# First four tiles of an eight-core layer: statistics interleaved, the bk load placed later, transposes and maxima reordered

**Profile.** One profiled execution on the slowest core, in us unless ns is written; L12 is line 12 of the kernel. 1 busy time (PEld: TensorE's weight loads), 2 busy tenths in 40 slices (PEclk: granted clock), 3 DMA queues, 4 the chain that ended last, 5 costly groups with the idle time before them and its releaser, 6 DMA issues.

```text
span 957.1 us, 13208 instructions; the slowest of 8 cores (955.2 to 957.1 us)
## 1 busy us (share of the span) xinstructions
PE 940.2 (98%) x4908; PEld 433.2 (45%) x4908; DVE 416.3 (43%) x617; ACT 327.8 (34%) x450; POOL 17.9 (2%) x29
## 2 busy tenths in 40 slices
PE   6999999999999999999999999999999999999998
PEld 4444444444444444444444444444444444444443
DVE  4555556655567117314711641471156117314611
ACT  2344444444364007304510630373045007304500
POOL 3010000000010000000000000000000000000000
PEclk9999999999999999999999999999999999999999
DMA  9969945545374130022012102800320130022011
GB/s 174 205 130 202 200 110 99 100 104 105 91 109 68 49 108 20 1 91 86 1 45 96 36 1 88 155 21 1 110 67 1 45 110 22 1 93 84 1 45 66
DMA packets 40334, 75.15 MB, mean 79 GB/s; under 512 B 19280, under 2 KB 19408, under 8 KB 40272
## 3 DMA queue, kind: packets, MB, share of 16 engines
q1 hardware_dynamic: 31600, 55.40, 19.9%
q0 software_dynamic: 8528, 18.88, 13.0%
q10 hardware_dynamic: 144, 0.03, 0.0%
HBM read 72.20 MB, written 16.78 MB: 93 GB/s over the span
## 4 chain that ended last, share of the span: by engine, by line
PE 96%; DMA 1%; DVE 1%; ACT 1%; issue 1%; POOL 0%; DVEq 0%; ACTq 0%; POOLq 0%
PE p L919 23%; PE p L706 23%; PE p L887 22%; PE p L859 12%; PE p L908 12%; PE p L878 1%; PE p L724 1%; DMA s_kvw<-wkt 1%; PE p L738 1%; PE p L698 1%; DMA s_wq<-x 1%; PE p L897 0%; ACT s_xnt L352 0%; ACT s_wo L366 0%; DVE s_msk L612 0%
## 5 line engine op out<-in xcount | busy, mean ns | idle before, releaser
L706 PE MATMUL p<-s_kvw,s_xnt 128*128 128x512 bf16 x1024 | 230.4, 381 | 4.7 <-DMA s_kvw<-wkt 2.7
L887 PE MATMUL p<-s_xnt,s_win 128*128 128x512 bf16 x1024 | 225.9, 379 | 1.4 <-DVE s_msk L612 1.4
L919 PE MATMUL p<-s_kvw,s_msk 128*128 128x512 bf16 x1024 | 226.4, 379 | 0.0
L641 DVE TENSOR_TENSOR s_x<-p,s_x 128x1024 f32<-128x1024 f32 x31 | 38.0, 1225 | 281.7 <-PE p L919 281.7
L887 PEld LDWEIGHTS p<-s_xnt,s_win 128*128 128x128 bf16 x1024 | 100.1, 98 | 122.5 <-issue 2.2
L919 PEld LDWEIGHTS p<-s_kvw,s_msk 128*128 128x128 bf16 x1024 | 100.2, 98 | 120.8
L418 ACT ACTIVATE s_phi<-p,s_bcol 128x512 bf16<-128x512 f32 x64 | 43.7, 683 | 321.2 <-PE p L859 321.2
L706 PEld LDWEIGHTS p<-s_kvw,s_xnt 128*128 128x128 bf16 x1024 | 98.6, 98 | 121.1 <-issue 8.5
L908 PE MATMUL p<-s_wo,s_phi 128*128 128x512 bf16 x512 | 115.9, 379 | 0.0
L859 PE MATMUL p<-s_xnt,s_wq 128*128 128x512 bf16 x512 | 114.6, 379 | 0.0
L908 PEld LDWEIGHTS p<-s_wo,s_phi 128*128 128x128 bf16 x512 | 50.1, 98 | 60.4
(11 more groups left out here) (85 smaller groups left out, 440.5 us busy)
## 6 DMA issues: line engine op xcount, KB each, us to landing
s_x<-x SPq DMA_DIRECT2D x60, 512.0 KB, 4.4
y<-s_x SPq DMA_DIRECT2D x31, 512.0 KB, 2.6
s_wo<-wot POOLq DMA_DIRECT2D x2, 2048.0 KB, 22.0
s_win<-wint POOLq DMA_DIRECT2D x1, 4096.0 KB, 67.7
s_kvw<-woutt POOLq DMA_DIRECT2D x1, 4096.0 KB, 31.0
s_wq<-x SPq DMA_DIRECT2D x4, 512.0 KB, 7.5
s_kvw<-wkt POOLq DMA_DIRECT2D x8, 256.0 KB, 10.6
s_kvw<-wvt POOLq DMA_DIRECT2D x8, 256.0 KB, 23.4
```

The source lines that it names most:

```text
L641: V.tensor_tensor(s_x[buf_x(s)], pp[slot], s_x[buf_x(s)], ALU.add).then_inc(v_y, 1)
L706: i = T.matmul(pp[slot][:, 512 * half:512 * (half + 1)], s_xnt[g][:, 512 * c + 128 * q:512 * c + 128 * (q + 1)], s_w[:, 1024 * c + 512 * h ...
L887: i = T.matmul(pp[slot][:, 512 * ab:512 * (ab + 1)], s_win[:, 2048 * c + c0:2048 * c + c0 + 128], s_xnt[g][:, 512 * c:512 * (c + 1)], star ...
L919: i = T.matmul(pp[slot][:, 512 * half:512 * (half + 1)], s_msk[:, 512 * n + 128 * i_:512 * n + 128 * (i_ + 1)], s_wout[:, 1024 * n + 512 * ...
```

**Timings so far.**

| | before |
|---|---|
| runs, us | 958.77, 958.67, 957.85 (median 958.67) |
| profiled execution, its own time | 958.19 us |
| its span, slowest core | 957.1 us (all cores 955.2 to 957.1) |
| TensorE matmul busy | 940.2 us, 98% |
| VectorE / ScalarE busy | 416.3 us, 43% / 327.8 us, 34% |
| chain that ended last | TensorE 96%, DMA 1%, VectorE 1%, ScalarE 1% |

**Reference program.**

```python
xn = layernorm(x)                       # x: 16 x 2048 x 1024, f32
q, k, v = xn@Wq.T+bq, xn@Wk.T+bk, xn@Wv.T+bv   # split into 16 heads of 64
q, k = phi(q), phi(k)                   # phi(z) = z + 1 if z > 0 else exp(z)
kv   = einsum('bhnd,bhnm->bhdm', k, v)
att  = einsum('bhnd,bhdm->bhnm', q, kv) / max(q . k_sum, EPS)
out  = x + att @ Wo.T + bo + tree_ffn(xn)   # 8 trees of depth 7: silu(W_in xn + b_in)
                                            # kept on one path, then W_out
```

**Patch.** Four moves, all in the handling of the first tiles. The load of `bk` waits for the seventh chunk of Wk instead of the fourth. VectorE takes the statistics of tile t+1 ahead of normalizing tile t, and the statistics and normalization of the fifth tile ahead of the four maxima; ScalarE's order follows, with the fifth tile's `rstd` between the second and third exponential. TensorE's warm-up is 54 and 14 transposes instead of 36 and 8, and the transposes of tiles 1 to 4 stand earlier among the chunk matmuls.

```diff
-        Y.wait_ge(d_wk[3], 16)
+        Y.wait_ge(d_wk[6], 16)
         Y.dma_start(out=s_bk1, in_=bass.AP(tensor=bk_d.tensor, offset=bk_d.offset,
...
-        for t in range(NF):
+        rstd(0)
+        for t in range(1, NF):
             rstd(t)
-            if t > 0:
-                copy_xt(t - 1, 2 * (t - 1))
+            copy_xt(t - 1, 2 * (t - 1))
         copy_xt(NF - 1, 2 * (NF - 1))
-        for t in range(NF):
-            exp_k(t)
+        exp_k(0)
+        exp_k(1)
         rstd(NF)
+        exp_k(2)
+        exp_k(3)
...
-        for t in range(NF):
+        ln_stats(0)
+        for t in range(1, NF):
             ln_stats(t)
-            ln_apply(t)
+            ln_apply(t - 1)
+        ln_apply(NF - 1)
...
         for t in range(NF):
             add_bk(t, t)
+        ln_stats(NF)
+        ln_apply(NF)
         for t in range(NF):
             max_k(t)
-        for t in (NF, NF + 1):
-            ln_stats(t)
-            ln_apply(t)
+        ln_stats(NF + 1)
+        ln_apply(NF + 1)
...
-        warm(36)
+        warm(54)
         transpose_xn(0, 0)
-        warm(8)
+        warm(14)
+        transpose_xn(1, 2)
         T.wait_ge(a_xt, 1)
         first(s_wk, d_wk, 0, (0,))
-        transpose_xn(1, 2)
-        first(s_wk, d_wk, 1, (0,))
         T.wait_ge(a_xt, 2)
+        first(s_wk, d_wk, 0, (1,))
+        transpose_xn(2, 4)
+        first(s_wk, d_wk, 1, (0, 1))
+        T.wait_ge(a_xt, 3)
         for c in (0, 1):
-            first(s_wk, d_wk, c, (1,))
-        transpose_xn(2, 4)
-        first(s_wk, d_wk, 2, (0, 1))
-        T.wait_ge(a_xt, 3)
-        for c in (0, 1, 2):
             first(s_wk, d_wk, c, (2,))
+        for c in (2, 3):
+            first(s_wk, d_wk, c, (0, 1, 2))
         transpose_xn(3, 6)
-        first(s_wk, d_wk, 3, (0, 1, 2))
+        first(s_wk, d_wk, 4, (0, 1, 2))
         T.wait_ge(a_xt, 4)
-        for c in range(4):
+        for c in range(5):
             first(s_wk, d_wk, c, (3,))
-        for c in range(4, 7):
+        for c in (5, 6):
             first(s_wk, d_wk, c, range(NF))
...
             first(s_wv, d_wv, 6, (t,))
-            first(s_wv, d_wv, 7, (t,)).then_inc(t_v, 1)
             if t == 2:
                 T.wait_ge(a_v, 1)
                 transpose_xn(NF, 0)
+            first(s_wv, d_wv, 7, (t,)).then_inc(t_v, 1)
```

**Estimate beforehand.** The prediction took TensorE as busy almost without a break from 23.23 us, with gains possible only ahead of that. It summed 958.67 + 2.5, less a little for a quicker bk transfer, to 960.9 us, range 958.2 to 963.2.

**Effect.** Run time stayed within half a per cent, up by 0.49%.

The changed kernel takes 963.18 us (median of five runs) against 958.67 before: ratio 1.0049, 95% interval 1.0037 to 1.0061, so it is slower by about 4.5 us. One of the five runs took 1153.93 us, with four cores at a lower clock, and stays out of the ratio and its interval. The profiled execution took 963.18 us, its span was 962.1 us on the slowest core (core 4) and 958.2 to 962.1 over all cores. In the changed kernel `proj` has moved to L711, the sum with bk to L515 and its preparation to L549.

What follows compares the result with a forecast made beforehand.

Steps and rivals of the forecast that it cites:

- The late bk: bk issued at about 24.1 us, landing at 34.2; VectorE's first sum starts at 34.9, 2.5 us later than before.
- The way to a faster kernel: bk lands within 5 us of issue, sums start about 2.3 us earlier: 956.4 us; faster by over 0.2%, chance 0.12.
- the clock: Slow matmuls of TensorE restarted after the wait for the sum; counted only in the range's upper end, 963.2 us.
- The lead in K: Earlier normalized tiles and transposes let TensorE run ahead through the K chunks by perhaps 2 to 3 us.
- The fifth tile: Gap of 0.96 us at 49.48 waiting for ScalarE's copies; transposes delay the third copy, so nothing counted won.

Runs made afterwards that it cites:

- the same order without them: The changed kernel with all K matmuls of the fourth tile put last and no discarded transposes ahead of them: 963.87 us, ratio 1.0050.

**Why the prediction was right in its direction and half the size.**

The prediction was 960.9 us, 2.2 over the kernel before, in a range of 958.2 to 963.2; the kernel took 963.18, 4.5 over it and at the range's upper end.

The main cause is the moved load of bk. With that line alone put into the kernel before, the time was 963.12 us against 959.11 for the kernel before beside it; with that line alone taken out of the changed kernel, 958.72 against 959.11. The other moves together change nothing that could be measured (ratio 0.9995, 0.9985 to 1.0006). They were not run one by one. The late bk acts twice: VectorE's sum of K and bk starts later, and TensorE, which waits for that sum before it can project to V, comes out of the wait at half its clock (on seven of the eight cores of the changed kernel).

**The late bk: right.** The prediction had bk issued at 24.1 us and landed 10.05 us later, with the first sum at 34.9, 2.5 us later than before. It was issued at 24.37, VectorE had it at 33.45, and the first sum started at 34.31, 1.96 us later. The way to a faster kernel, a bk that lands within 5 us, did not come about. While it was on its way, the page of transfers shows the weights' queue q0 and the queue q1 of bk and x both at work on the same engines (changed kernel, core 4, 24 to 34 us: packets, MB, share of 16 engines; then bk's own load: count, KB, us from issue to landing):

```profile
q0 software_dynamic: 617, 1.13, 74.7%
q1 hardware_dynamic: 200, 0.75, 30.1%
...
s_phi<-bk SPq DMA_DIRECT2D x1, 512.0 KB, 9.0
```

The Trainium skill, page "DMA: Bandwidth & Descriptors", section "Queues, rings and completion order", has each DMA engine go round-robin between the queue rows that hold work for it. These shares agree as far as they go: both queues moved data in the same 10 us. The later bk, with weights still queued, took 9.08 us from issue to VectorE, against 10.05 before.

**The step that failed: the clock.** The prediction let everything behind the wait move by the 2.5 us of the late sum and no more. It knew that a TensorE restarted after a wait could be slow, but put that only into the upper end of its range and not into the sum. By its own figures TensorE would be done with K 2 to 3 us sooner and the first sum would start 2.5 us later, which makes a wait of some 5 us; the clock behind such a wait was a term of the sum, and it stood at nothing. On the slowest core TensorE stood idle for 3.80 us, its granted clock fell to 0.50 (1.2 GHz) and stayed there for 5.5 us, and the V projection took 2.39 us longer than on a core that had waited 1.60 us. Kept busy through the wait with discarded transposes, TensorE kept its clock in the V projection on every core, and the kernel took 961.97 us where the same order without them took 963.87; the traces show the clock on every core, while the intervals of the two times overlap. The Trainium skill, page "TensorE: Matmul & The Clock Gate", section "Loop structure matters more than you think", sets a loop whose matmuls each wait for a DMA, with the lower clock, against one in which VectorE empties PSUM while matmuls follow on. The trace agrees with the first: here the DMA wait came by way of VectorE's sum.

**The lead in K: right in kind, worth nothing.** The prediction had TensorE run ahead through the K chunks by 2 to 3 us. TensorE did finish K sooner, by 1.85 us on the mean of eight cores (30.80 against 32.65). With bk late, the lead only made the wait longer. With bk put back, V started 1.57 us sooner on the mean, and six cores then waited for chunks of Wv, up to 1.70 us. So the way to 956.4 us, which took the sums starting some 2.3 us sooner for a gain of the same size in time, left these chunks out.

**The fifth tile: nothing won, and something lost.** The prediction counted neither a gain nor a loss for the fifth tile's transposes, which now stand ahead of the third tile's last chunk of Wv. The way from the start of V to the fifth tile grew by 0.56 us where the clock stayed up. TensorE's wait for ScalarE's copy grew from 0.96 to 1.30 us: ScalarE's copy of the third tile's V comes first, it waits for matmuls that now stand behind the transposes, and in the changed kernel ScalarE stood idle for 0.47 us ahead of it.

The sum, from slowest core to slowest core: 1.96 (bk) + 2.39 (clock) + 0.56 (fifth tile) = 4.91 us, where the forecast had about 2.2. On the mean of eight cores the fifth tile came 3.7 us later (52.46 against 48.76), and the later start of V was the largest part of it, 1.81 us.

**What to carry to other kernels.**

A small load may be held back only by its slack: on the slowest core bk had 2.49 us (on another core, none), and it was held back by 5.25 while the weights still filled the transfers. When a change makes TensorE faster ahead of a wait and the wait's end later, take the sum of both as idle time and price the clock too: here 3.80 us of idle time cost another 2.39 us behind it, and on the other cores that lost clock, after 3.24 to 5.51 us, 1.1 to 2.6. Filling a wait helps only if it does so on the core where the wait is longest, since that core is the time: with 54 discarded transposes two of eight cores still lost their clock and the kernel took 963.13 us, with 92 none did and it took 961.97.

**What the runs showed of the hardware.**

The length of the wait does not by itself say whether the clock falls. With 54 discarded transposes, cores that waited 2.39 and 2.61 us for the sum lost their clock (0.70 over the next 5.6 us on one), while core 2 of the same execution waited 2.95 us and kept 1.00:

```profile
35.17 12.94 PE L711 MATMUL p<-s_kvw,s_xnt 128*128 128x512 bf16 x57 [2.95 <-DVE s_win L515]
```

```profile
35.20:41.00 5.80, 5.69 (x26) 2.44 (x27) 4.84 (x7) 2.58 (x4) 0.00 (x0) 1.00 0.90 197
```

The granted clock of the records cannot always be trusted at the start of a trace. On the slowest core of the kernel before it reads 1.00 from 14 to 20 us, although two matmuls took 1.01 us at 14.03; later, at the full clock, six took 1.46 us. On the slowest core of the changed kernel the same stretch reads 0.72.

```profile
21.49 1.46 PE L706 MATMUL p<-s_kvw,s_xnt 128*128 128x512 bf16 x6 [0.52 <-ACT s_xnt L352]
```
